# Class token's output product with its high and low parts as two blocks of 64 weight columns, and the last group's rows stored in three column parts from two queues

### What does this kernel compute?

```python
def _L0_attn_ref(x, Wq, bq, Wk, bk, Wv, bv):
    ...
    attn = jax.nn.softmax(scores, axis=-1)
    out = jnp.einsum('bsde,bseh->bsdh', attn, v)
    return out.reshape(x.shape[:-1] + (EMB,))

def _L0_ffn_ref(x, W, bias, A, Bf, coeffs, scales):
    out = jnp.einsum('bsd,od->bso', x, W) + bias
    xa = jnp.einsum('bsd,erd->ebsr', x, A)
    w = coeffs * scales
    upd = jnp.einsum('ebsr,eor,e->bso', xa, Bf, w)
    return out + upd
h = _L0_tok_ref(L0_tok_A_abslog, L0_tok_A_phase, x, 1024)
h = jnp.concatenate([jnp.broadcast_to(cls_tok, (h.shape[0], 1, h.shape[2])), h], axis=1)
h = h + _L0_attn_ref(_layernorm(h, axis=-1), L0_attn_Wq, ...)
h = h + _L0_ffn_ref(_layernorm(h, axis=-1), L0_ffn_W, ...)
return h
```

### Which lines change?

The class token's column is laid out once, by ScalarE, as 128 weight columns of which 64 hold the high and 64 the low part (`c2w`, in the memory of the attention keys, after their last use). One pass then multiplies both parts by one part of the weights, which leaves 16 passes in place of 24 for each half, and the high and low parts' results come out on partitions 0 to 63 and 64 to 127 of `Q`. VectorE evacuates 32 partitions of the first, ScalarE 32 of the second, and GpSimd adds the two before the class row is stored. Around the attention of group 16 the second half is split after 8 passes in place of 12. The last group's second half is computed and evacuated as two parts of 256 columns, the last one in `T`, and its rows are stored in parts of 512, 256 and 256 columns, two of the 4 rows from SyncE and two from ScalarE.

```diff
@@ -47,7 +47,7 @@
     return before[-1] if before else None
 
 
-F1_FIRST, F1_SECOND, V_FIRST, CLS_SPLIT = 2, 16, 14, 12
+F1_FIRST, F1_SECOND, V_FIRST, CLS_SPLIT = 2, 16, 14, 8
 
 
 C_ID, C_PERM, C_MV, C_MQ, C_MK, C_POW = 0, 128, 256, 260, 264, 268
@@ -175,12 +175,16 @@
             htok.append(sb(f"htok{i}", [P, K, P]))
         E = sb("E", [P, L])
         ET = sb("ET", [P, B * S, D])
-        QA, KB = sb("QA", [P, B, R, D]), sb("KB", [P, B, S, D])
+        QA = sb("QA", [P, B, R, D])
+
+        with ExitStack() as under_keys:
+            c2w = sb("c2w", [P, K, 2, N], F32R, under_keys)
+        KB = sb("KB", [P, B, S, D])
         pm, pt = sb("pm", [P, R, K, C]), sb("pt", [P, R, K, C])
         qm = sb("qm", [P, R, 8, 16])
         xc = sb("xc", [P, 2, R * C])
         xr, xi = (xc[:, i, :].rearrange("p (r c) -> p r c", r=R) for i in range(2))
-        cls_y = pm[:, :, :, :].rearrange("p r k c -> p (r k c)")
+        cls_y, cls_lo = (t[0:C, :, :, :].rearrange("p r k c -> p (r k c)") for t in (pm, pt))
         qt = pt[:, :, :, :].rearrange("p r k c -> p (r k c)")[:, 0:R * P].rearrange("p (r a b) -> p r a b", r=R, a=8)
         qkc = sb("qkc", [P, 2, B, D])
         qk, vt = sb("qk", [P, QK]), sb("vt", [P, G, 32])
@@ -192,7 +196,8 @@
         var1, rs1, var2, rs2, cls_var1, cls_rs1, cls_var2, cls_rs2 = (stat[:, i + 4:i + 5] for i in range(8))
 
         cls_htok = sb("cls_htok", [P, K, P])
-        c1h, c1l, c2h, c2l = (sb(n, [P, K], F32R) for n in ("c1h", "c1l", "c2h", "c2l"))
+        c1h, c1l = (sb(n, [P, K], F32R) for n in ("c1h", "c1l"))
+        c2p = sb("c2p", [P, K, 2], F32R)
         c2 = sb("c2", [P, K])
 
         cls_e = ET[:, 16:16 + S, :].rearrange("p n d -> p (n d)")
@@ -258,7 +263,7 @@
                  var1_ready rs1_ready qk_done qk_evac v_done vt_ready vb_ready qk_written qk_in
                  kb_ready qb_ready s_done sub_done exp_done et_ready o_done ot_ready ott_done otok_done
                  c_ready hi2_done lo2_done otok_read var2_ready h2b_ready f0_done f1_done y0_done y_ready
-                 y_out filled cls_var cls_biased cls_split cls_added cls_ready cls_product cls_rows cls_out dve_passed sp_passed dve_chain act_chain pool_chain""".split()
+                 y_out filled cls_var cls_biased cls_split cls_added cls_ready cls_spread cls_product cls_moved cls_rows cls_out f2_done y2_done dve_passed sp_passed dve_chain act_chain pool_chain""".split()
         s = {n: sem(n) for n in names}
         LAST = GROUPS - 1
         k_halves = [slice(0, K // 2), slice(K // 2, K)]
@@ -298,6 +303,14 @@
                 step(i, i % 2)
 
 
+        def store_last(eng, rs):
+
+            for cols, name, count in ((slice(0, 512), "y0_done", LAST), (slice(512, 768), "y_ready", LAST), (slice(768, L), "y2_done", 1)):
+                eng.wait_ge(s[name], count)
+                for r in rs:
+                    eng.dma_start(out[:, (LAST - 1) * R + (1 + r):(LAST - 1) * R + (2 + r), cols].rearrange("c o n -> c (o n)"),
+                                  E[C * r:C * r + C, cols]).then_inc(s["y_out"], 16)
+
         with nc.Block() as block:
             @block.sync
             def _(sp):
@@ -342,8 +355,8 @@
                                      E[C * r:C * r + C, :]).then_inc(s["y_out"], 16)
 
                 def store_cls():
-                    wait("cls_rows", 2)
-                    sp.dma_start(out[:, 0, :], cls_y[0:C, :]).then_inc(s["cls_out"], 16)
+                    wait("cls_rows", 4)
+                    sp.dma_start(out[:, 0, :], cls_y).then_inc(s["cls_out"], 16)
 
                 def load_wq(k):
                     sp.dma_start(ring[:, k % RING, :], wq.rearrange("(a k) n -> a k n", k=K)[:, k, :]).then_inc(wq_in[k % RING], 16)
@@ -378,13 +391,15 @@
                         load_x(i + 2)
                     if not attend:
                         store_cls()
-                    if later(i, 2):
+                    if attend and later(i, 2):
                         store(i - 1)
+                    if not attend:
+                        store_last(sp, (0, 1))
                     if load:
                         turn_qk(i + 1, 1 - u)
 
                 steps(sp, start, step)
-                sp.wait_ge(s["y_out"], 64 * LAST)
+                sp.wait_ge(s["y_out"], 64 * (LAST - 1) + 3 * 64)
                 sp.wait_ge(s["cls_out"], 16)
 
             @block.gpsimd
@@ -535,6 +550,13 @@
                     link(g.tensor_tensor(rs2, var2, half[:, :], ALU.pow))
                     t = tok[:, :, :].rearrange("p k a -> p (k a)")
                     g.tensor_tensor(t, t, ffn_bias[:, :], ALU.add).then_inc(s["h2b_ready"], 1)
+
+                def cls_whole():
+                    pool.wait_ge(s["cls_rows"], 2)
+                    for half_ in range(2):
+                        at = slice(512 * half_, 512 * half_ + 512)
+                        pool.wait_ge(s["cls_moved"], half_ + 1)
+                        g.tensor_tensor(cls_y[:, at], cls_y[:, at], cls_lo[:, at], ALU.add).then_inc(s["cls_rows"], 1)
 
                 def cls_scale_second():
 
@@ -586,6 +608,8 @@
                         powers_second(i + 2)
                     if attend and not load:
                         cls_scale_second()
+                    if not attend:
+                        cls_whole()
                     if attend:
                         scale_second(i, htok[u])
 
@@ -668,6 +692,18 @@
                     for q, ks in enumerate(k_halves):
                         act.wait_ge(s["c_ready"], 2 * (n - 1) + (q + 1))
                         a_.activation(hh[w][:, ks, :], hw[w][:, ks, :], ACT.Copy).then_inc(s["hi2_done"], 1)
+
+                def cls_low(half_):
+
+                    at = slice(512 * half_, 512 * half_ + 512)
+                    act.wait_ge(s["cls_product"], half_ + 1)
+                    act.wait_ge(s["cls_biased"], 1)
+                    a_.activation(cls_lo[:, at], Q[N:N + C, at], ACT.Copy, scale=cls_rs2[N:N + C, :]).then_inc(s["cls_moved"], 1)
+
+                def cls_columns():
+                    act.wait_ge(s["cls_ready"], 1)
+                    act.wait_ge(s["s_done"], LAST + 1)
+                    a_.activation(c2w[:, :, :, :], c2p[:, :, :].bitcast(F32).unsqueeze(3).to_broadcast([P, K, 2, N]), ACT.Copy).then_inc(s["cls_spread"], 1)
 
                 def seed(n):
                     src, _, _, bank = unit(n)
@@ -787,6 +823,8 @@
                     if not later(i, 2):
                         return
                     attend, load, ahead = parts(i)
+                    if attend and not load:
+                        cls_columns()
                     if attend:
                         exponential(i)
                     if load:
@@ -798,6 +836,10 @@
                         late_parts((i - 5) // 4)
                     if attend:
                         attended_hi(i, u)
+                    if not attend:
+                        cls_low(0)
+                        cls_low(1)
+                        store_last(act, (2, 3))
                     if load:
                         keys(i + 1)
                         values(i + 1)
@@ -937,7 +979,14 @@
                 def cls_output(half_):
 
                     at = slice(512 * half_, 512 * half_ + 512)
-                    return passes(Q[:, at], (c2h, c2l, of_token), fh, fl, at)
+                    of = [(k, a) for k in range(K) for a in (fh, fl)]
+                    def columns(n, k, a):
+                        for c in range(0, 512, 256):
+                            m = mm(Q[:, 512 * half_ + c:512 * half_ + c + 256], c2w[:, k, :, :].rearrange("p i n -> p (i n)"),
+                                   a[:, k, at.start + c:at.start + c + 256], start=(n == 0 and c == 0), stop=(n == 2 * K - 1), skip_group_check=True)
+                        return m
+
+                    return [lambda n=n, k=k, a=a: columns(n, k, a) for n, (k, a) in enumerate(of)]
 
                 def output_first(n, w):
 
@@ -947,8 +996,17 @@
                         run(first_half[K * q:K * q + K])
                     pe.wait_ge(s["lo2_done"], n)
                     run(first_half[2 * K:]).then_inc(s["f0_done"], 1)
+                    if one_of(n, LAST):
+                        last_output(n, w)
+                        return
                     pe.wait_ge(s["otok_read"], n + 1)
                     run(second_half(w)[:F1_FIRST])
+
+                def last_output(n, w):
+
+                    pe.wait_ge(s["otok_read"], n + 1)
+                    run(passes(F[:, 512:768], group(w), fh, fl, slice(512, 768))).then_inc(s["f1_done"], 1)
+                    run(passes(T[:, 0:256], group(w), fh, fl, slice(768, L))).then_inc(s["f2_done"], 1)
 
                 def expert(n):
 
@@ -1073,10 +1131,12 @@
                     output_first(i - 1, 1 - u)
                     if attend:
                         scores(i)
-                    run(second_half(1 - u)[F1_FIRST:F1_SECOND])
+                    if attend:
```

(29 more changed lines are left out.)

### Where does the old version spend its time?

The page is one execution under the profiler, slowest core; times in us unless marked ns, Lnnn a source line. Parts: engine busy times, 40 slices in busy tenths (PEclk is TensorE's granted clock), DMA queues, the critical chain, the costliest instruction groups (busy, mean ns, idle before and its releaser), DMA issues.

```text
span 547.5 us, 11400 instructions
## 1 busy us (share of the span) xinstructions
PE 502.2 (92%) x4610; PEld 457.1 (83%) x4610; DVE 406.8 (74%) x516; ACT 217.9 (40%) x292; POOL 242.4 (44%) x203
## 2 busy tenths in 40 slices
PE   2566967988999999999999999999999999999996
PEld 1223426968999999999999999999999999999996
DVE  3969846449888878778888777778777778887663
ACT  1243555363525265435253643434342525352400
POOL 0007742431576664545857545544352616150322
PEclk9987878999999999999999999999999999999999
DMA  8952200111030212121112121212122120203011
GB/s 347 406 217 56 79 11 1 26 30 40 12 77 20 69 41 57 40 41 49 41 48 51 40 50 40 49 40 50 41 49 51 38 57 29 57 20 65 14 41 48
DMA packets 50013, 34.68 MB, mean 63 GB/s; under 512 B 35856, under 2 KB 44176, under 8 KB 49456
## 3 DMA queue, kind: packets, MB, share of 16 engines
q1 hardware_dynamic: 49280, 31.73, 21.1%
q10 hardware_dynamic: 688, 2.32, 1.1%
HBM read 21.30 MB, written 12.75 MB: 62 GB/s over the span
## 4 chain that ended last, share of the span: by engine, by line
PE 79%; DVE 13%; DMA 3%; ACT 3%; issue 1%; ACTq 0%; DVEq 0%
PE F L824 28%; PE Q L824 27%; PE T L842 6%; PE T L884 4%; DMA lora_b<-in_fb 3%; PE HT L851 2%; PE F L920 2%; PE Q L959 2%; PE F L959 2%; DVE pm L1136 1%; PE F L931 1%; PE T L959 1%; PE T L933 1%; DVE bn L1121 1%; DVE hl L1237 1%
## 5 line engine op out<-in xcount | busy, mean ns | idle before, releaser
L824 PE MATMUL F<-fh,hh 128*128 128x256 f32 x512 | 105.5, 287 | 0.0
L824 PE MATMUL F<-fl,hh 128*128 128x256 f32 x512 | 102.6, 282 | 0.0
L824 PE MATMUL Q<-wh,hh 128*128 128x256 f32 x384 | 88.9, 297 | 0.0
L824 PE MATMUL Q<-wl,hh 128*128 128x256 f32 x384 | 83.2, 282 | 0.0
L824 PEld LDWEIGHTS F<-fh,hh 128*128 128x128 f32 x512 | 78.6, 189 | 1.5
L824 PEld LDWEIGHTS F<-fl,hh 128*128 128x128 f32 x512 | 78.7, 188 | 0.0
L524 POOL TENSOR_TENSOR QA<-qkc,cst 128x1024 f32<-128x1024 f32 x16 | 33.8, 2110 | 94.7 <-DMA qkc<-qk_scratch 82.8
L824 PE MATMUL F<-fh,hl 128*128 128x256 f32 x512 | 68.6, 287 | 0.0
L670 ACT ACTIVATE hh<-hw 128x512 fp32r<-128x512 f32 x32 | 20.2, 632 | 117.9 <-DVE hw L1234 116.5
L824 PEld LDWEIGHTS F<-fh,hl 128*128 128x128 f32 x512 | 64.0, 188 | 0.7
L824 PEld LDWEIGHTS Q<-wh,hh 128*128 128x128 f32 x384 | 63.4, 189 | 1.1
(11 more groups left out here) (237 smaller groups left out, 881.1 us busy)
## 6 DMA issues: line engine op xcount, KB each, us to landing
out_rows<-E SPq DMA_DIRECT2D x64, 128.0 KB, 2.1
stage<-in_wt SPq DMA_DIRECT2D x4, 1024.0 KB, 10.6
ring<-in_wq SPq DMA_DIRECT2D x8, 512.0 KB, 12.6
qk_scratch<-qk SPq DMA_DIRECT2D x16, 256.0 KB, 3.0
qkc<-qk_scratch SPq DMA_DIRECT2D x16, 256.0 KB, 2.6
wsum<-in_wkv SPq DMA_DIRECT2D x1, 2048.0 KB, 21.4
xc<-in_x SPq DMA_DIRECT2D x32, 64.0 KB, 2.3
lora_a<-in_fa ACTq DMA_DIRECT2D x1, 1024.0 KB, 12.6
```

Source lines behind the costliest of these rows:

```text
L824: m = mm(dst[:, at:at + 256], take(t, k), a[:, k, cols.start + at:cols.start + at + 256], start=(n == 0 and at == 0), stop=(n == 3 * K - 1 ...
```

### How fast was the old version?

| | |
|---|---|
| time, median of 3 runs | 550.25 us (550.2 to 552.54) |
| time of the profiled execution | 549.3 us |
| span of the profiled execution | 547.5 us, granted clock 0.977 |
| TensorE busy | 502.2 us, 92% of the span |
| VectorE, GpSimd, ScalarE busy | 406.8, 242.4, 217.9 us |
| shares of the chain that ended last | TensorE 79%, VectorE 13%, DMA 3%, ScalarE 3% |
| one store of a row group from `E`, issue to landing | 2.1 us (median of 64, 128 KB each) |
| the stretch 518.13 to 530.99 us | TensorE busy for 12.86 us of 12.86 |
| the stretch 530.99 to 542.40 us | TensorE busy for 11.38 us of 11.41, granted clock 1.00 |

### What happened to the run time?

Faster: a run takes 1.1% less time than it did.

The kernel after took 544.87 us (median of 4, 544.24 to 546.79) against 550.93 us (median of 4, 550.2 to 552.54) for the kernel before beside it. The ratio is 0.9892, with a 95% interval of 0.9857 to 0.9927. The profiled executions lie closer together, with spans of 545.0 and 547.5 us: the traced execution of the kernel before took 549.3 us, 1.6 us less than the median of its kernel, and that of the kernel after 546.79 us, 1.9 us more than its median. They differ ahead of the change as well. So the change is read in the last stretch: from where the chain enters the class token's product to the end of the span.

The account below looks back on a forecast made before the run. TensorE was taken to bound the kernel where the change acts. The gain, 3.8 us for fewer matmuls, less 0.1 us of wait, plus 1.3 us in the tail, sums to 5.0 us, giving 545.2 us, range 543.8 to 547.0 us.

Parts of the forecast that it names:

- 1.3 us in the tail: After the last matmul: last evacuation 0.6 us in place of 1.08 us, store issuing 0.86 us in place of 1.72 us.
- That TensorE bounds the kernel there: From 518.4 us the chain of waits stays on TensorE through the class token's and last group's matmuls, up to 542.39 us.
- 32 matmuls at 0.119 us, less 0.1 us: In the class product, 32 of 96 matmuls removed give 3.8 us; 0.1 us is lost before group 16's attention turn.
- The fillings still cover the waits: Around group 16's attention turn, 16 matmuls (1.9 us) about match VectorE's steps before it and cover about 1.5 us behind.
- SyncE is free in time, by half a microsecond: GpSimd's additions end near 536.7 us, leaving SyncE about 2.6 us for five issues of 0.43 us before the last part.
- The rival, GpSimd's additions twice as long: SyncE reaches its last stores some 3 us late, TensorE loses a microsecond; end near 549.5 us; within 0.5%, chance 0.08.

### Why was the prediction right, and the two terms that were mis-sized?

The prediction was 545.2 us in a range of 543.8 to 547.0 us, from a gain of 5.0 us: 3.8 us for 32 matmuls fewer, less 0.1 us of wait, and 1.3 us in the tail. The measured time is 544.87 us. The main cause of the outcome is the shorter class product: with it alone the last stretch, from the class product to the end, took 25.7 us in place of 29.1 us and the time fell to 0.9934 of the kernel before. The second is the tail: with only the last group's rows split and stored from two queues the stretch took 27.3 us. The two gains, 3.4 and 1.8 us, add up to the 5.2 us by which the whole change shortens it.

- **That TensorE bounds the kernel there: right.** The chain of waits stays on it from the class product to the last matmul in both kernels, so matmuls left out come off the time. With the product alone changed, the tail stayed at 5.1 us.
- **32 matmuls at 0.119 us, less 0.1 us: mis-sized by 0.3 us.** They brought 3.40 us and not 3.7 us. The prediction priced them at the rate of the last group's product (96 in 11.40 us). But the class product had run faster, 0.115 us each in its first piece (48 in 5.50 us), so 32 fewer are worth 3.7 us at that rate; and the 64 that remain run slower than they did, at 0.118 to 0.120 us (32 in 3.79 to 3.83 us), which takes back 0.2 to 0.3 us. The wait of 0.1 us did not come: VectorE's transpose was through at 527.29 us, 0.2 us before TensorE reached the turn of the attention. The piece behind the attention's small matmuls does take some 0.2 us more than its count, 2.09 us for 16, but so it did before, 2.92 us for 24, and that cancels. Every product from one repeated column, in both kernels, has a median matmul of 276 to 278 ns, and the class product from 128 stored columns 281 to 283 ns, like the group's. So the layout goes with the rate; no run changed the layout alone.
- **The fillings still cover the waits: right, with a slip in the reading.** Behind the turn the prediction set 1.9 us of matmuls against "the two additions" and a conversion, "about 1.5 us". The two additions alone take 1.41 us, and with the conversion of 0.64 us they would not have been covered. TensorE waits for one of them, 0.70 us, and the conversion, so 16 matmuls of 1.90 us do cover them. With the split after 12 passes only 8 matmuls stood there: the last group's product was held up 0.3 us, and the stretch grew from 23.85 to 24.4 us.
- **1.3 us in the tail: right in kind, 0.5 us too small.** The evacuation gave 0.44 us (1.08 to 0.64 us) and the issuing 0.87 us (1.72 to 0.85 us), as forecast. Left out was that less time passes from the last issue to the end of the span: 2.13 us with stores of 128 KB, 1.65 us with 32 KB, another 0.48 us. On second queues the Trainium skill, DMA: Bandwidth & Descriptors, "Issuing engines are not separate DMA queues", says that issuing from several engines saves only the sequencer's time. The trace agrees: with all twelve part stores on SyncE's queue 1.53 us passed from the last issue to the end, and with two queues 1.65 us, so the stores themselves did not end sooner for the second queue.
- **SyncE is free in time, by half a microsecond: right.** The class row's store left it at 539.71 us, its stores of the earlier parts were out by about 541.9 us, and the last part was ready at 542.46 us. It holds only with two queues: with all twelve part stores on SyncE the tail was 5.4 us, 0.3 us longer than before the change. Part of that is the class row's own doing, since SyncE waited 1.4 us for it while the first half lay ready.
- **The rival, GpSimd's additions twice as long: did not come.** They took 2.54 us for both, and ended 2.1 us before the last matmul.

The two misses have opposite signs, -0.3 and +0.5 us. It is in part luck, then, that the sum of 5.0 us lay within 0.2 us of the 5.2 us measured in the last stretch, and so is the nearness of 545.2 to 544.87 us: the median of the times moved by 6.1 us, and by 5.9 us when both kernels were timed again, and the kernel before took 550.93 us beside it, not the 550.25 us that the prediction started from. The remaining 0.7 to 0.9 us is not accounted for by any trace, and the intervals (0.9857 to 0.9927, and 0.9881 to 0.9943) hold 5.2 us as well. Executions of the kernel before were themselves up to 4.7 us apart (549.17 to 553.9 us in one set), and two traces of the kernel after entered the last stretch at 521.15 and 519.41 us.

### What carries over to other kernels?

Where a product has one column only, its high and low parts can share a load of weights and save a third of the passes; price the saving from the rows of that very product, expect its rate to move when its operands are laid out differently, and look at what is left to cover the waits around it. In a tail, narrow parts pay only if the queue that issues them keeps up: before cutting the stores finer, count the issues that stand ahead of the last one, at 0.42 to 0.46 us each, and look for a store ahead of them that still waits for its data. For a change of 1%, compare one stretch of two traces from a point that both share, not their spans: here the spans showed 2.5 us of a gain of 5.2 us.

### What did the runs show of the hardware?

- The granted clock of the setup differed between executions. Sixteen matmuls ahead of the loop took 1.90 us in the trace before and 3.03 to 3.39 us in the seven others, also in the kernel that changed only the tail (3.24 us). From 125 to 130 us the granted clock was 1.00 in the trace before and 0.66 to 0.81 in the others. In the stretch from 60 to 90 us the granted clock was 0.77 in one trace of the kernel after and 0.83 in the other. The Trainium skill, TensorE: Matmul & The Clock Gate, Part 1, says that the point at which the clock rises varies between runs of one kernel. The two traces show that and more: from 80 to 82 us the clock was 0.50 in the one and 0.63 in the other, and from 66 to 68 us, where the one had 0.50, the other had 1.00.
- The time from the last store's issue to the end of the span fell with the size of the store: 2.13 and 2.15 us at 128 KB, 1.89 us at 64 KB (one trace), 1.5 to 1.8 us at 32 KB (five traces).
- An evacuation of 256 columns took 0.64 us and one of 512 columns 1.08 us, so halving it saved 0.44 us and not 0.54.
- Matmuls of 256 columns whose 128 weight columns were one stored column repeated had a median of 276 to 278 ns, those with 128 stored columns 281 to 283 ns, at a granted clock of 1.00.
